# Self-attention scores from compact q and k on 32-row by 64-column tiles of the array, causal mask added by bf16 matmuls, new PSUM layout and order

## What was changed

q and k are no longer padded. `qk` holds 128 columns of q and 32 of k; a ScalarE copy repeats k four times (`kr`), two transposes give a 256-column `qTk`, and `kx` is k masked to its kv head, once for each sequence. Four bf16 matmuls write the causal mask to four banks, and eight matmuls, on tiles of 32 rows and 64 columns of the array, add the scores, 256 of them in each row of a bank. Maximum and subtraction become four and two instructions. All PSUM uses get other banks, every engine's order inside a step is new, the pipeline spans 14 tiles where it spanned 12, and some waits that the order makes superfluous are gone. The second stage is the same but for its banks.

```diff
-SKEW = 12
+SKEW = 14
-RESIDUAL_LAG = 1
-CONTEXT_LAG = 1
+RESIDUAL_LAG = 0
+CONTEXT_LAG = 4
...
-    put("qkpad", qk.reshape(P, -1))
+    put("causal", np.where(np.arange(SEQ)[None, :] > pos[:, None], NEG, 0.0))
...
-        bA, bE, bC, bD = ps0, ps4, ps2, ps5
-        hid = [ps1, ps6, ps7, ps3]
+        bA, bE, bC, bD = ps2, ps4, ps6, ps3
+        hid = [ps5, ps7, ps0, ps1]
...
 @block.tensor
+                u, s = t - 1, k - 1
+                    after(pe, S.kr, u)
+                    tr(ps3[:, 0:P], qk[s % 2][:, 0:P], K.ident)
+                    tr(ps3[:, P:2 * P], kr[s % 4][:], K.ident).then_inc(S.qT, 1)
...
+                    mm(ps6[:, 0:G * SEQ], ident16[:], mask16[:], start=True, stop=False).then_inc(S.mk2, 1)
...
+                    mm(ps0[:, 0:G * SEQ], ident16[:], mask16[:], start=True, stop=False).then_inc(S.mk1, 1)
...
+                    mm(ps2[:, 0:G * SEQ], ident16[:], mask16[:], start=True, stop=False).then_inc(S.mk3, 1)
...
+                    mm(ps5[:, 0:G * SEQ], ident16[:], mask16[:], start=True, stop=False).then_inc(S.mk0, 1)
...
+                    after(pe, S.kx, u)
+                    for bb in range(2):
+                        for r, bank in enumerate([ps5, ps0, ps6, ps2]):
+                            m = mm(bank[SEQ * bb:SEQ * (bb + 1), 0:G * SEQ], qTk[s % 2][SLOT * r:SLOT * (r + 1), SEQ * bb:SEQ * (bb + 1)],
+                                   kx[s % 2][SLOT * r:SLOT * (r + 1), G * SEQ * bb:G * SEQ * (bb + 1)], start=False, stop=True)
+                    m.then_inc(S.scores, 1)
...
-                    mm(ps0[:, 0:256], qT_s[s % 2][:, 256:384], kfm[s % 2][:], start=True, stop=True)
-                    mm(ps0[:, 256:512], qT_s[s % 2][:, 384:512], kfm[s % 2][:], start=True, stop=True).then_inc(S.s1, 1)
...
-                    mm(ps1[:, 0:256], qT_s[s % 2][:, 0:128], kfm[s % 2][:], start=True, stop=True)
-                    mm(ps1[:, 256:512], qT_s[s % 2][:, 128:256], kfm[s % 2][:], start=True, stop=True).then_inc(S.s0, 1)
...
-                    tr(ps4[:, 0:P], qkp[s % 2][:, R * P:(R + 1) * P], K.ident).then_inc(S.kT, 1)
...
-                    for r in range(R):
-                        m = tr(ps7[:, r * P:(r + 1) * P], qkp[s % 2][:, r * P:(r + 1) * P], K.ident)
-                    m.then_inc(S.qT, 1)
 @block.scalar
+                    cp(qTk[s % 2][:], ps3[:, 0:2 * P]).then_inc(S.qTc, 1)
...
+                    cp(kr[s % 4][:].rearrange("p (r z) -> p r z", r=R), qk[s % 2][:, P:QKW].unsqueeze(1).broadcast_to([P, R, G * DH])).then_inc(S.kr, 1)
...
-                    cp(qT_s[s % 2][:], ps7[:]).then_inc(S.qTc, 1)
 @block.vector
-                    V.tensor_reduce(nmx1[s % 4][:], ps0[:].rearrange("p (h k) -> p h k", k=SEQ), AX.X, ALU.max, negate=True).then_inc(S.max1, 1)
...
-                    V.tensor_reduce(nmx0[s % 4][:], ps1[:].rearrange("p (h k) -> p h k", k=SEQ), AX.X, ALU.max, negate=True).then_inc(S.max0, 1)
...
-                    V.tensor_reduce(kf[s % 4][:], ps4[:, 0:P].rearrange("p (b k) -> p k b", b=2), AX.X, ALU.add).then_inc(S.kf, 1)
...
+                    V.tensor_reduce(nmx2[s % 4][:], ps6[:, 0:G * SEQ].rearrange("p (h k) -> p h k", k=SEQ), AX.X, ALU.max, negate=True).then_inc(S.max2, 1)
...
+                    tt(sm0[s % 2][:, 256:512].rearrange("p (h k) -> p h k", k=SEQ), ps0[:, 0:G * SEQ].rearrange("p (h k) -> p h k", k=SEQ),
+                       nmx1[s % 4][:].unsqueeze(2).broadcast_to([P, G, SEQ]), ALU.add).then_inc(S.sub1, 1)
...
 @block.gpsimd
+                    tt(kx[s % 2][:].rearrange("p (b g k) -> p b g k", b=2, g=G), qTk[s % 2][:, P:2 * P].rearrange("p (b k) -> p b k", b=2).unsqueeze(2).broadcast_to([P, 2, G, SEQ]),
+                       K.gmask.unsqueeze(1).unsqueeze(3).broadcast_to([P, 2, G, SEQ]), ALU.mult).then_inc(S.kx, 1)
...
+                    tt(qk[s % 2][:].rearrange("p (m c j) -> p c m j", c=2, j=DH // 2), rc[s % 2][:].rearrange("p (c m j) -> p c m j", c=2, j=DH // 2),
+                       rs[s % 2][:].rearrange("p (c m j) -> p c m j", c=2, j=DH // 2), ALU.add).then_inc(S.qk, 1)
```

More of the change, by code:

```diff
@@ L303, in _ @@
             sp.dma_start(bq_c[:], brow[0:1, E:2 * E].rearrange("o (p c) -> (o p) c", c=1)).then_inc(bcol_loaded, 16)
-            qlo, qhi = _C["qkpad"]
             vlo, vhi = _C["vpad"]
-            for i in range(2):
-                sp.dma_start(qkp[i][:], consts[:, qlo:qhi]).then_inc(pads_loaded, 16)
-            for i in range(4):
+            for i in range(8):
                 sp.dma_start(vb[i][:], consts[:, vlo:vhi]).then_inc(pads_loaded, 16)
@@ L385, in _ @@
             pe.wait_ge(cst_loaded, 16)
-            pe.wait_ge(S.setup_v, 10)
-            pe.wait_ge(pads_loaded, 160)
+            pe.wait_ge(S.setup_v, 12)
+            pe.wait_ge(pads_loaded, 192)
             def step(t, k, i):
+                u, s = t - 6, k - 6
+                if live(u):
+                    after_dma(pe, c_loaded[s % 4], turn(i, s, 4))
+                    after_last(pe, (S.x1p, u + 1), (S.attTc, u + 1), (S.U, u - 3), (S.vc, u - 1), (S.x1p, u), (S.attTc, u))
+                    mm(ps1[:, 0:P], W.Wk, cT[s % 4][:], start=True, stop=True)
+                    mm(ps1[:, P:2 * P], cT[s % 4][:], W.Wv, start=True, stop=True).then_inc(S.kv, 1)
+                u, s = t - 1, k - 1
+                if live(u):
+                    after(pe, S.kr, u)
+                    tr(ps3[:, 0:P], qk[s % 2][:, 0:P], K.ident)
+                    tr(ps3[:, P:2 * P], kr[s % 4][:], K.ident).then_inc(S.qT, 1)
+                u, s = t - 8, k - 8
+                if live(u):
+                    after(pe, S.w5, u)
+                    tr(ps4[:, 0:P], w5[s % 2][:, H:H + P], K.ident)
+                    tr(ps4[:, P:2 * P], pd[s % 2][:], K.ident).then_inc(S.PT, 1)
+                u, s = t - 4, k - 4
+                if live(u):
+                    after_last(pe, (S.exp3, u + 2), (S.attn, u - 1), (S.exp3, u + 1), (S.attn, u - 2))
+                    after(pe, S.oc, u)
+                    for rp in range(R // 2):
+                        m = tr(ps2[:, rp * P:(rp + 1) * P], o_s[s % 2][:, rp * P:(rp + 1) * P], K.ident)
+                    m.then_inc(S.oT, 1)
                 u, s = t, k
@@ L395, in step @@
+                u, s = t - 10, k - 10
+                if live(u):
+                    after(pe, S.x2Tc, u)
+                    mm(ps6[:, 0:EXPERTS], x2T[s % 4][:], W.Wg, start=True, stop=True).then_inc(S.gate, 1)
                 u, s = t - 6, k - 6
                 if live(u):
[L397 to L400, removed]
+                    after_last(pe, (S.sub0, u + 4), (S.q2c, u - 1), (S.sub0, u + 3), (S.q2c, u - 2))
+                    mm(ps5[:, 0:P], W.Wq, x1T[s % 4][:], start=True, stop=True).then_inc(S.q2, 1)
@@ new lines, in step @@
+                u, s = t - 3, k - 3
+                if live(u):
+                    after_last(pe, (S.qTc, u + 2), (S.oc, u - 1), (S.pTc0, u - 1), (S.qTc, u + 1), (S.oc, u - 2), (S.pTc0, u - 2))
+                    for q in range(4):
+                        m = tr(ps3[:, q * P:(q + 1) * P], pr0[s % 2][:, q * P:(q + 1) * P], K.ident)
+                    m.then_inc(S.pT0, 1)
+                u, s = t - 3, k - 3
+                if live(u):
+                    after_last(pe, (S.PTc, u - 5), (S.x2p, u - 6), (S.cxc, u - 6), (S.pTc1, u - 1), (S.PTc, u - 6), (S.x2p, u - 7))
+                    for q in range(4):
+                        m = tr(ps4[:, q * P:(q + 1) * P], pr1[s % 2][:, q * P:(q + 1) * P], K.ident)
+                    m.then_inc(S.pT1, 1)
@@ new lines, in step @@
+                u, s = t - 8, k - 8
+                if live(u):
+                    after_last(pe, (S.vc, u + 2), (S.x1p, u + 3), (S.attTc, u + 3), (S.U, u - 1), (S.vc, u + 1), (S.x1p, u + 2))
+                    after(pe, S.PTc, u)
+                    mm(ps1[:, 0:E], PT[s % 2][:, P:2 * P], V[s % 4][:], start=True, stop=True).then_inc(S.od, 1)
+                u, s = t - 1, k - 1
+                if live(u):
+                    after_last(pe, (S.LG, u - 9), (S.x2Tc, u - 9), (S.exp2, u - 1), (S.LG, u - 10), (S.x2Tc, u - 10), (S.exp2, u - 2))
+                    mm(ps6[:, 0:G * SEQ], ident16[:], mask16[:], start=True, stop=False).then_inc(S.mk2, 1)
@@ new lines, in step @@
+                u, s = t - 1, k - 1
+                if live(u):
+                    after_last(pe, (S.q2c, u - 5), (S.sub0, u - 1), (S.q2c, u - 6), (S.sub0, u - 2))
+                    mm(ps5[:, 0:G * SEQ], ident16[:], mask16[:], start=True, stop=False).then_inc(S.mk0, 1)
+                u, s = t - 11, k - 11
+                if live(u) and s % 4 == 3:
+                    after_last(pe, (S.pTc0, u + 8), (S.qTc, u + 10), (S.oc, u + 7), (S.pTc0, u + 7), (S.qTc, u + 9), (S.oc, u + 6))
+                    after(pe, S.oh, i * 2 + s // 4)
+                    mm(ps3[:, 0:20], tri16[:], onehot[s // 4 % 2][:], start=True, stop=False)
+                    for n in range(4):
```

(243 more changed lines are left out.)

413 lines of the change are left out of this document (125 added, 288 removed).

## What the kernel has to compute

```python
def _L0_attn_ref(x, Wqa, Wqb, Wkva, Wkvb, Wout, bout):      # H=16, KVH=4, D=8
    q = (x @ Wqa @ Wqb).reshape(b, s, H, D)
    kv = (x @ Wkva @ Wkvb).reshape(b, s, KVH, D, 2)
    k, v = (kv[..., 0], kv[..., 1])
    q = _rope(q); k = _rope(k)
    k = jnp.repeat(k, g, axis=2); v = jnp.repeat(v, g, axis=2)
    scores = jnp.einsum('bqhd,bkhd->bhqk', q, k) * scale
    scores = jnp.where(causal[None, None], -jnp.inf, scores)
    w = jax.nn.softmax(scores, axis=-1)
    out = jnp.einsum('bhqk,bkhd->bqhd', w, v).reshape(b, s, E)
    return out @ Wout + bout
x = _layernorm(x + _L0_attn_ref(x, ...))
x = _layernorm(x + _L0_xattn_ref(x, ctx, ctx, ...))   # 16 heads, strided mask
x = _layernorm(x + _L0_ffn_ref(x, ...))               # expert by argmax of x @ Wg + bg
```

## The kernel as it stood

| | us |
|---|---|
| median of three runs (lowest to highest) | 731.08 (730.82 to 731.69) |
| profiled execution, its time | 731.2 |
| its span in the trace | 729.2 |

### Profiler output for the unedited kernel

How to read it: one execution, slowest core, us unless ns; L and a number is a source line. 1 busy time by engine, 2 the same in 40 slices (tenths; PEclk the granted TensorE clock), 3 DMA queues, 4 the chain that set the end, 5 groups by cost and what they waited for, 6 DMA issues and landing times. The chain is left out here.

```text
span 729.2 us, 20549 instructions
## 1 busy us (share of the span) xinstructions
PE 664.9 (91%) x6116; PEld 540.8 (74%) x6116; DVE 576.5 (79%) x2432; ACT 522.4 (72%) x1870; POOL 460.3 (63%) x821
## 2 busy tenths in 40 slices
PE   2999999999999999999999999999726999999970
PEld 1789999999999999999999999998513444444430
DVE  1589999999999999999999999999731556655550
ACT  0799999999999999999999999999302433333320
POOL 1355667777777777777777677676650465666563
PEclk9999999999999999999999999999956999999995
DMA  5101011111111110110110110120035444444210
GB/s 184 30 28 31 25 35 38 34 39 35 34 36 33 33 40 29 33 40 29 33 39 29 36 36 29 39 70 8 17 98 164 132 131 121 142 119 135 63 36 11
DMA packets 41228, 41.46 MB, mean 57 GB/s; under 512 B 7181, under 2 KB 32820, under 8 KB 41056
## 3 DMA queue, kind: packets, MB, share of 16 engines
q1 hardware_dynamic: 36704, 32.40, 15.0%
q0 software_dynamic: 4480, 8.53, 3.5%
HBM read 30.49 MB, written 11.20 MB: 57 GB/s over the span
## 5 line engine op out<-in xcount | busy, mean ns | idle before, releaser
L676 ACT ACTIVATE gl<-ps,wr 128x512 f32<-128x512 f32 x76 | 52.1, 687 | 93.4 <-PE ps L541 92.4
L1051 POOL DMA_INDIRECT out<-on,ids x76 | 74.9, 986 | 56.6 <-issue 53.6
L1011 POOL DMA_INDIRECT routed_rows<-x,ipos x64 | 67.7, 1058 | 56.2 <-POOL x L1008 54.0
L541 PE MATMUL ps<-xrT,wr 128*128 128x512 f32 x152 | 74.1, 612 | 0.9 <-DVE xrT L944 0.9
L545 PE MATMUL ps<-gl,wr 128*128 128x512 f32 x152 | 68.4, 593 | 0.0
L632 ACT ACTIVATE pr<-ps,nmx 128x64 f32<-128x64 f32 x256 | 61.2, 348 | 1.4 <-DVE nmx L757 1.4
L650 ACT ACTIVATE pr<-ps,nmx 128x64 f32<-128x64 f32 x256 | 59.8, 324 | 0.0
L985 POOL TENSOR_TENSOR qkp<-rc,rs 64x160 f32<-64x160 f32 x64 | 33.0, 516 | 34.1 <-DVE rs L725 34.1
L1033 POOL TENSOR_TENSOR rstd<-ve,cst 128x1 f32<-128x1 f32 x64 | 36.9, 577 | 27.5 <-DVE ve L853 27.5
L948 DVE TENSOR_SCALAR on<-rr,mv,rstd 128x128 f32<-128x128 f32 x76 | 21.2, 343 | 37.5 <-POOL rstd L1046 37.5
L541 PEld LDWEIGHTS ps<-xrT,wr 128*128 128x128 f32 x152 | 28.4, 197 | 30.2 <-issue 28.3
(11 more groups left out here) (172 smaller groups left out, 2394.7 us busy)
## 6 DMA issues: line engine op xcount, KB each, us to landing
wr<-wpack SPq DMA_DIRECT2D x19, 514.5 KB, 3.5
xr<-routed_rows SPq DMA_DIRECT2D x19, 264.0 KB, 2.8
xT<-xT_in SPq DMA_DIRECT2D x64, 64.0 KB, 1.9
x_in<-x SPq DMA_DIRECT2D x64, 64.0 KB, 1.8
cT<-cT_in SPq DMA_DIRECT2D x64, 64.0 KB
routed_rows<-padrows SPq DMA_DIRECT2D x7, 264.0 KB, 2.3
out<-on,ids POOLq DMA_INDIRECT x76
cst<-consts SPq DMA_DIRECT2D x1, 1129.0 KB, 5.3
```

Source lines behind the costliest of these rows:

```text
L541: mm(hid[fc][:], hw_[:, fc * P:(fc + 1) * P], xrT[(k - 1) % 2][:], start=True, stop=True).then_inc(S.h_ps, 1)
L676: nc.scalar.activation(gl[(k - 1) % 2][:, fc, :], hid[fc][:], ACT.Gelu, bias=wr[(k - 1) % 4][:, FF + FC * E + fc:FF + FC * E + fc + 1]).th ...
L1011: Q.indirect_dma_start(xs, bass.IndirectOffsetOnAxis(ipos[s // 4 % 2][:, (s % 4):(s % 4) + 1], 0), x2[s % 8][:], None, bounds_check=DUMMY ...
L1051: Q.indirect_dma_start(out, bass.IndirectOffsetOnAxis(ids[(k - 2) % 4][:, q:q + 1], 0), on[(k - 2) % 4][:, q, :], None, bounds_check=TOKEN ...
```

## Expected

The prediction took TensorE to bound the kernel before, and VectorE after the change. About 0.47 us less for each of 64 tiles, 30 us, against about 4 us more in the drain, gave 705 us, range 680 to 734.

## Timing with the edit

Run time went up by 2.9%.

| | us |
|---|---|
| the changed kernel, median of four runs (lowest to highest) | 752.66 (749.94 to 754.46) |
| the kernel before, beside it | 731.18 (730.82 to 731.69) |
| ratio, 95% interval | 1.029 (1.0258 to 1.0322) |
| profiled execution after, its time and span | 749.94, 748.1 |

What follows compares the result with a forecast made beforehand.

Steps and rivals of the forecast that it cites:

- what bounds the kernel before is TensorE: First stage: TensorE never shows a gap, 170.00 us busy of 170, 7.73 us a tile; VectorE and ScalarE follow.
- the eight tile matmuls run beside each other, 0.86 us, with masks of 0.43: First-stage scores: four tiles at once, eight matmuls 0.86 us, four masks 0.43; net TensorE loses 0.5 to 0.9 a tile.
- VectorE then binds, with four maxima of 256 columns at 0.32 us, and a tile takes 7.2 to 7.3 us: First stage after the change: VectorE's work comes out about even, waits on TensorE shrink, period 7.2 to 7.3 us.
- 64 tiles at 0.47 us less give 30 us: First stage: a period about 0.47 us shorter, 64 times, saves 30 us.
- the two further pipeline steps cost about 4 us: Drain of the pipeline: two more steps at an estimated half period each add about 4 us.
- row tiles one after another, 850 us: Strongest slower way: eight score matmuls cost 3.44 us, a tile 1.9 more, about 850 us; slower in all 0.17.
- VectorE binding at 7.8 us a tile, 740 us: Milder slower way: VectorE's shorter, more numerous instructions bind at 7.8 us a tile, 740 us; slower in all 0.17.

## Afterwards

### Why the prediction was wrong

**The cause of the loss.** The changed kernel took 752.66 us against 731.18 because the loops of TensorE and of VectorE over 8 tiles no longer ran from instructions held on the chip. At every jump back the head of the loop was fetched again: TensorE stood still for 3.6 and 1.8 us at the first one and for 5.5 us on average, the engines behind it for up to 6.0 us, and in each pass its granted clock was at half for 6.8 us (at the first, from 178.5 to 185.3 us). A pass of 8 tiles took 65.6 to 66.3 us, where it had taken 62.05. With 100 idle instructions (waits that are satisfied already) ahead of TensorE's loop, which move it in the program and change nothing else, the kernel took 725.24 us; with 60 ahead of VectorE's loop as well it took 716.51 us, ratio 0.9795 (0.9771 to 0.9819) to the kernel before, and a pass took 57.9 us. In the other direction, 85 idle instructions ahead of VectorE's loop made the unchanged old kernel slower, 742.19 us. So the 2.9% are the place of the loops in the program, and 36 us of the changed kernel's time (752.66 to 716.51) are what it cost, net of the 4.6 us by which the idle instructions delay the first tile. (The two times come from two sessions; the kernel before took 731.18 us in the one and 731.52 in the other.)

That a taken jump can miss is stated in the Trainium skill, "Runtime: NRT & Kernel Launch", section "Instruction fetch mechanics": instructions come sequentially in blocks of 256, TensorE's store holds 2048 and the others' 512, and a jump to a block that isn't there waits for a transfer. The traces agree on TensorE's block (transfers of 16,384 bytes, about 10 us apart, in straight code) and on the wait. They differ in two points, and there the measurement decides: the Trainium skill has 16 KiB blocks and a window of two blocks, but the transfers on the second queue, which follow VectorE's loop, are of 8,192 bytes, and TensorE's old loop of 1519 instructions, six blocks long, jumped back without any transfer. How many blocks either loop touched follows only from such sizes, and is an inference; that moving the loop removes the transfers is measured.

**Step: what bounds the kernel before is TensorE.** Right. It had no gap in 170 us, and with 0.5 us a tile less, VectorE and ScalarE came up to 97% busy (272.26 and 270.80 us of 280).

**Step: the eight tile matmuls run beside each other, 0.86 us, with masks of 0.43.** They do run beside each other, but all eight at once and not four: they start within 0.05 us, and the next instruction starts after 0.74 us and has waited for VectorE by then, so 0.74 is the most that they cost. From the starts of their two parts, 0.27 us apart, 0.53 us is an estimate. The masks took 0.54 us with the pause ahead of the tile matmuls. Four full-array matmuls had taken 1.72.

**Step: VectorE then binds, with four maxima of 256 columns at 0.32 us, and a tile takes 7.2 to 7.3 us.** Right: 0.33 us, and 7.24 us a tile, once no loop was fetched again (7.76 before). VectorE waited 1.0 us in 350, and TensorE's weight load behind the score matmuls waited for VectorE's `U` in each of the 48 tiles of that stretch, 24.2 us in all.

**Step: 64 tiles at 0.47 us less give 30 us.** Here the prediction failed. It multiplied the step by 64 as if the passes of the loop joined without cost. It counted 88 matmul records a tile before, and the change adds 9 on balance (6692 in the run after, 6116 before, over 64 tiles), but more instructions were taken to cost only their time on the engine. They lengthened TensorE's loop from 1519 to 1650 instructions, jump to jump, and the shorter code ahead of it put its start 27 instructions earlier in the program, VectorE's 42 earlier. Which of the two, length or start, made the difference no run separated; the start alone suffices to undo it. Five jumps took back 5 times 8.1 us (330.1 us for the five passes against 289.5 with both loops moved), while the step saved 5 times 4.1 (62.05 to 57.9), so the five passes together ended 20 us slower than before.

**Step: the two further pipeline steps cost about 4 us.** Under-sized. From the last tile's first matmul to the first expert matmul the kernel before took 62.2 us (491.9 to 554.0), the changed one 74.4 (499.7 to 574.2), and with both loops moved 74.8. So the drain grew by 12 to 13 us, whatever the place of the loops. That is about 6 us for each of the two added steps of 7.24 us. The prediction took half a step for each and entered 4 us for both; half a step twice would have been 7.2. A likely reading is that a step of the drain, with little other work in it, still lasts as long as its chain of waits from engine to engine; no run separated the depth from the new order, so this stays open.

**The ways to the slower side that the prediction named** (row tiles one after another, 850 us; VectorE binding at 7.8 us a tile, 740 us) did not happen. The time came out slower by a way it had not considered.

The measured terms close the sum: 731.2 us, less 33.3 for the shorter step (64 times 0.52), plus 12.2 for the drain, plus 40.6 for the five jumps, is 750.7, and the profiled execution took 749.94. Without the jumps' 40.6 it is 710 us, and the run with both loops moved, less its 4.6 us of delay, gives 712 (both are estimates): the drain would have left the forecast of 705 us some 5 to 7 us low.

Beside each other, the spans from the trace (us):

```
                                    before    changed   both loops moved
start to the first jump back        188.6     175.3     180.8
five passes of 8 tiles              310.3     330.1     289.5
from the loop's end to the end      230.4     242.7     244.1
```

The first line holds the fill and 24 tiles at a shorter step (24 times 0.52 is 12.5 us, which leaves 176.1), and with the loops moved the 4.6 us of delay; the second shows the gaps (and what they hide); the third the drain, since the second stage takes the same time in all (146 to 148 us from the first to the last of its hidden-layer matmuls).

### What to carry to other kernels

When a change adds instructions to a loop of a thousand and more, or moves its start, look at the instruction queues and at the engine's wait "issue" just behind the jump back: gaps that recur at one line once each pass, with transfers in every pass, are code and not work, and a few idle instructions ahead of the loop, here 100 and 60, test it in one run. Judge a step's worth by a pass without such gaps; here a change that measured 2.9% slower is 2.1% faster once its loops lie well. And price a deeper pipeline in the drain at most of a step for each stage: here two steps of 7.24 us came with 12 to 13 us, though the order had changed too.

### What was not expected of the hardware

- The same loop, of the same length, is fetched again in each pass or never, by where it begins: 67 transfers of 16 KB or 22, and 6.0 to 6.7 us a pass for TensorE's loop alone; with VectorE's loop moved too, 8.1 us.
- A gap of 5.5 us on TensorE costs more than itself: the granted clock was 0.50 for 6.8 us in each pass, from within the gap on, and a pass lost 6.0 to 6.7 us to TensorE's jump (65.6 to 66.3 against 59.6), even with VectorE's own gap of 1.8 us still hidden in it.
- A refetch on VectorE alone left the clock at 1.00 and cost 1.7 us a pass in the changed kernel (59.6 against 57.9) and 1.9 in the old one.
